# Graph message passing on one core: VectorE's late messages first, seeds and loads in another order, and a third of ScalarE's squares per unit

## The chip, the cores and the metric

The kernel is one program on one core of a Trainium2 chip. The core has TensorE (PE in the rows; its weight loads are PEld), VectorE (DVE), ScalarE (ACT), GpSimd (POOL) and SyncE (SP), and 16 DMA engines. The metric is the device time of one execution in microseconds; lower is better. The kernel is written by hand engine by engine: the order of each engine's instructions is the order of the program text, and engines wait for one another through semaphores (`wait_ge`).

## What is computed

```python
row, col = edge_index                      # src, dst: 5000 edges, dst sorted; 10000 nodes
edge_feature = silu(edge_rbf @ We1 + be1) @ We2 + be2      # (5000, 512)
msg = edge_feature * x[col]
agg = segment_sum(msg, row, num_segments=10000)
gnn = x + (silu(agg @ Wn1 + bn1) @ Wn2 + bn2)
out = layernorm(x + gnn)                   # over 512 features, no scale or shift
```

Nodes that no edge points to have `agg = 0`, so their output is the normalised row `x + row_half` with one shared row (`row_half` is half of what the two node layers make of zero). All matrix products are made of three products of high and low parts of the factors.

## The kernel before, in words

**Edge phase.** The 5000 edges are 40 tiles of 125, in `ROUNDS` = 10 rounds `m` of `J` = 4 tiles `j`. For tile n = 4m + j, TensorE adds 12 matmuls (`layer2`, L865, L866, L875) onto a bank of PSUM, `z_bank[n % 2]`, that ScalarE has filled with the bias row `be2` beforehand (`put_be2`, L624, the copy of L629, called "seed" here). VectorE multiplies the bank with the gathered row of `x` (`message`, L1152, L1158), and GpSimd scatters the message to its sorted place in `msg_rows` in DRAM (`scatter_msg`, L461). Seed n must wait for message n-2, since it refills that message's bank, and TensorE's tile n waits for seed n. Between tiles TensorE makes the hidden layer of the next round (`layer1`), which ScalarE turns into `act_hi` and `silu` (`hidden`, L617: two activations for each of four chunks) and VectorE into `act_lo` (`hidden_low`). The counting sort of the edges by `src` runs in small steps beside this (`sort_step`, `after_sort_slot`, `index_tables`).

**The last three tiles.** Tiles 37 to 39 are "late": their messages are also split into high and low parts (`split_late` on ScalarE, `low_late` on VectorE) and TensorE adds those that belong to the first node block itself (`add_late`, L1035), so that the load of the first block need not wait for their scatter. Their scatter (L471) counts on another semaphore, `late_out`.

**Base units.** Beside the edge phase every row of `x` is normalised as if no edge came to it, in `UNITS` = 20 units of 512 rows, a ring of four buffers `base`. The first `PLAIN` = 11 units belong to the edge phase. A unit has steps at fixed ticks (a tick is one tile; `STEP_TICK`, L57): load (SP), stats (tick 7 + 3u for unit u, VectorE), second (8 + 3u: VectorE and ScalarE), var (9 + 3u), pow (GpSimd), shift (VectorE), norm and late (12 + 3u and 13 + 3u: ScalarE, two tiles each, L678), store (SP). The variance of a tile is made either by VectorE (`bn_stats`, `bn_aggr`, L1232 and L1236) or by ScalarE (a square with an accumulator, `squares_of`, L652; VectorE then gives the sums, L1199, and the centre, L1208). In units below `PLAIN` ScalarE squares tiles 2 and 3, VectorE has tiles 0 and 1 (`by_squares`, L201). Each engine's `base_step(tick)` does whatever falls on that tick.

**Turn from edges to nodes.** After its last round SP waits for the landing of all scatters but the late ones (L381), loads the messages of the first node block in four column chunks (`load_msgs(0)`, L304, semaphores `first_in`), waits for them, loads base unit 11 (L344), stores base unit 8 (L319), and, once the late scatters have landed and `wn1_lo` is made (it lies in the same buffer), loads the second block's messages (`load_msgs(1)`, L310). GpSimd, behind its last scatter, gathers the own rows of node blocks 0 and 1 (`gather_own`, L493, four DMAs of 128 rows each) and at each later block m those of block m + 2.

**Node phase.** There are `BLOCKS` = 10 blocks of 512 sorted messages. TensorE turns them (`first_turned` L1041 for block 0, `turn_msgs` L1021 for the others), VectorE makes the segment sums as a scan (`scan`, L1448), and then the two node layers follow (`layer3` L1048, in block 0 partly as `first_hi` and `first_lo`; `layer4` L1080). TensorE has no other work here.

## Time and profile before

| | us |
|---|---|
| three runs before | 454.34 (median), 453.39, 458.20 |
| the profiled execution, its own time | 455.25 |
| its span, first to last instruction | 453.5 |
| PE busy in the span | 421.1 (93%) |
| DVE busy | 359.1 (79%) |
| ACT busy | 307.0 (68%) |
| POOL busy | 284.4 (63%) |
| mean granted TensorE clock | 0.979 of full speed |

In a timeline row the first number is the start and the second the length; "x4" is four instructions in a row; what stands in brackets is how long the engine had been idle before it and which event ended that. Matmuls of PE overlap: a row of 512 columns is 0.39 us long but the next starts 0.23 us later, so PE's pace is read from starts. A windows row has, for a stretch, each engine's busy time with the count of its instructions in brackets (PE, PEld, DVE, ACT, POOL), then the granted clock (1.00 is full), the DMA engines' busy share and GB/s.

### The profile page before, as it was taken

What the parts mean: (1) busy time and instruction counts of PE and PEld (TensorE: products, weight loads), DVE (VectorE), ACT (ScalarE), POOL (GpSimd) and SP (SyncE); (2) the same over time, 40 slices, a digit from 0 to 9 for tenths busy, and PEclk for the clock granted to TensorE, in tenths of its full rate; (3) what the DMA queues carried; (4) which work ended last, traced back from release to release, by engine and by line L of the source; (5) the groups of instructions that cost most, each with busy time, mean ns of one, the idle gap of its engine ahead of it and who ended that gap; (6) DMA issues with size and microseconds to landing.
All of it is one profiled execution on the core that took longest, in us unless ns stands there. A gap on an engine that the chain in (4) does not pass through costs nothing.

```text
span 453.5 us, 6535 instructions
## 1 busy us (share of the span) xinstructions
PE 421.1 (93%) x2076; PEld 339.2 (75%) x2076; DVE 359.1 (79%) x856; ACT 307.0 (68%) x561; POOL 284.4 (63%) x261
## 2 busy tenths in 40 slices
PE   6989999999999998687999999999999999999960
PEld 4767878888887786565888888888888888878850
DVE  2996789889999967666869797979889797968470
ACT  4653667978967897444495858586776868685720
POOL 6858368788888885372037475757574747462660
PEclk9999999999999999898999999999999999999995
DMA  7685679889999998599279858484846444211110
GB/s 231 181 302 157 145 217 247 224 301 333 274 334 304 368 284 243 173 304 359 104 215 400 291 160 269 150 269 151 269 152 226 148 152 133 88 73 58 49 75 37
DMA packets 47224, 95.79 MB, mean 211 GB/s; under 512 B 16769, under 2 KB 21121, under 8 KB 44374
## 3 DMA queue, kind: packets, MB, share of 16 engines
q1 hardware_dynamic: 19668, 50.59, 33.5%
q0 software_dynamic: 27104, 44.77, 31.9%
q8 instruction: 16, 0.26, 0.2%
q14 instruction: 18, 0.15, 0.1%
q10 hardware_dynamic: 418, 0.02, 0.1%
HBM read 59.00 MB, written 42.02 MB: 223 GB/s over the span
## 4 chain that ended last, share of the span: by engine, by line
PE 65%; DMA 15%; DVE 12%; issue 2%; ACT 2%; POOL 1%; SPq 0%; POOLq 0%; DVEq 0%
DMA out_rows<-base 8%; PE y_bank L1055 7%; PE y_bank L1060 7%; PE y_bank L1056 7%; PE z_bank L1088 5%; PE z_bank L1089 5%; PE z_bank L1093 5%; PE s_bank L1030 4%; DMA msgs<-msg_rows 4%; PE z_bank L865 3%; PE z_bank L866 3%; PE z_bank L875 3%; PE s_bank L1088 2%; PE s_bank L1093 2%; PE s_bank L1089 2%
## 5 line engine op out<-in xcount | busy, mean ns | idle before, releaser
L1131 DVE TENSOR_TENSOR act_lo<-silu,act_hi 128x500 fp32r<-128x500 f32 (+2 forms) x80 | 53.1, 678 | 43.4 <-ACT silu L781 36.8
L865 PE MATMUL z_bank<-we_lo,act_hi 128*125 128x512 f32 x160 | 65.3, 408 | 6.3 <-ACT z_bank L629 3.8
L436 POOL DMA_INDIRECT rows<-in_x,dst_int x40 | 54.1, 1352 | 15.3 <-issue 11.2
L866 PE MATMUL z_bank<-we_hi,act_hi 128*125 128x512 f32 x160 | 63.0, 394 | 0.0
L769 ACT ACTIVATE act_hi<-agg_T 128x512 fp32r<-128x512 f32 (+1 forms) x40 | 24.9, 623 | 55.5 <-DVE agg_T L1458 55.5
L678 ACT ACTIVATE base<-base,base_shift,base_rstd 128x512 f32<-128x512 f32 (+1 forms) x79 | 59.8, 812 | 3.9 <-DVE base_shift L1252 3.9
L476 POOL DMA_INDIRECT msg_rows<-rows,pos_int x37 | 48.2, 1304 | 20.6 <-issue 14.8
L1055 PE MATMUL y_bank<-act_hi,wn_lo 128*128 128x512 f32 (+1 forms) x152 | 59.3, 390 | 0.4 <-ACT silu L781 0.4
L1056 PE MATMUL y_bank<-act_hi,wn_hi 128*128 128x512 f32 (+1 forms) x152 | 59.0, 388 | 0.0
L503 POOL TENSOR_TENSOR base_rstd<-base_var,minus_half 128x4 f32<-128x4 f32 x20 | 25.7, 1285 | 49.3 <-DVE base_var L1247 49.1
L493 POOL DMA_INDIRECT rows<-in_x,own_index x40 | 42.0, 1050 | 17.2 <-issue 10.2
L558 POOL DMA_INDIRECT out_rows<-rows,store_index x40 | 42.7, 1068 | 15.6 <-issue 9.8
L1458 DVE TENSOR_TENSOR_SCAN agg_T<-mask,agg_T,s_bank 128x512 f32<-128x512 bf16 (+1 forms) x36 | 43.9, 1244 | 4.0 <-PE s_bank L1030 4.0
L510 POOL DMA_INDIRECT out_rows<-base,base_index x35 | 38.2, 1092 | 12.8 <-issue 9.4
L649 ACT ACTIVATE squares<-base,base_centre 128x512 bf16<-128x512 f32 (+1 forms) x57 | 40.6, 717 | 6.2 <-DVE base_centre L1208 5.4
L875 PE MATMUL z_bank<-we_hi,act_lo 128*125 128x512 f32 x160 | 44.0, 396 | 0.1
L1088 PE MATMUL z_bank<-wn_lo,act_hi 128*128 128x512 f32 (+1 forms) x108 | 43.6, 404 | 0.0
L1089 PE MATMUL z_bank<-wn_hi,act_hi 128*128 128x512 f32 (+1 forms) x108 | 42.4, 392 | 0.0
L865 PEld LDWEIGHTS z_bank<-we_lo,act_hi 128*125 128x125 f32 x160 | 29.7, 185 | 16.0 <-ACT z_bank L629 5.8
L1199 DVE SCALAR_TENSOR_TENSOR base<-base,row_half 128x512 f32<-128x512 f32 (+1 forms) x57 | 37.0, 685 | 5.3 <-DMA base<-in_x 5.3
L608 ACT ACTIVATE act_hi<-y_bank,be_col 128x500 fp32r<-128x500 f32 x38 | 25.7, 678 | 22.6 <-PE y_bank L845 16.1
L1060 PE MATMUL y_bank<-act_lo,wn_hi 128*128 128x512 f32 (+1 forms) x152 | 40.6, 389 | 0.0
(216 smaller groups left out, 1048.4 us busy)
## 6 DMA issues: line engine op xcount, KB each, us to landing
base<-in_x SPq DMA_DIRECT2D x19, 1024.0 KB, 8.2
out_rows<-base SPq DMA_DIRECT2D x11, 1024.0 KB, 11.2
msgs<-msg_rows SPq DMA_DIRECT2D x8, 1024.0 KB, 8.4
...
base<-in_L_gnn_We SPq DMA_DIRECT2D x4, 256.0 KB, 6.6
...
```

Of the source, the lines that this page charges most:

```text
L436: pool.indirect_dma_start(out=rows[0:RP, xd_slot(m), j, :], out_offset=None, in_=x, in_offset=bass.IndirectOffsetOnAxis(ap=dst_int[:, J * ...
L476: pool.indirect_dma_start(out=msg_rows[:, :], in_=rows[0:RP, xd_slot(m), j, :], in_offset=None, out_offset=bass.IndirectOffsetOnAxis(ap=po ...
L678: nc.scalar.activation(t, t, ACT.Identity, bias=base_shift[0:n, u % 2, k:k + 1], scale=base_rstd[0:n, u % 2, k:k + 1]).then_inc(s["base_ro ...
L865: pe.matmul(bank, hi[:, k, :], we2_lo[:, k, :], start=False, stop=False, skip_group_check=True)
L866: pe.matmul(bank, hi[:, k, :], we2_hi[:, k, :], start=False, stop=False, skip_group_check=True)
L875: mm = pe.matmul(bank, lo[:, k, :], we2_hi[:, k, :], start=False, stop=(k == C - 1), skip_group_check=True)
L1055: pe.matmul(bank, wn1_lo[:, k, w], act_hi[:, 0, k, e], start=(k == 0), stop=False)
L1056: pe.matmul(bank, wn1_hi[:, k, w], act_hi[:, 0, k, e], start=False, stop=False)
L1060: mm = pe.matmul(bank, wn1_hi[:, k, w], act_lo[:, 0, k, e], start=False, stop=(k == C - 1))
L1088: pe.matmul(bank, act_hi[:, 1, k, w], wn2_lo[:, k, :], start=(k == 0), stop=False)
L1089: pe.matmul(bank, act_hi[:, 1, k, w], wn2_hi[:, k, :], start=False, stop=False)
L1131: nc.vector.tensor_tensor(target, whole, high.bitcast(F32), ALU.subtract).then_inc(s[name], 1)
```

## The change

Line numbers of the changed kernel differ by a few; the rows of order below carry the numbers of their own kernel.

1. **Squares.** In units below 11 ScalarE squares tiles 1, 2 and 3, and VectorE has only tile 0 for `bn_stats` and `bn_aggr`. The scratch buffer of a square is `squares[k % 2]`, so the square of tile 3 waits until that of tile 2 is complete, counted on `base_square`.
2. **Seeds.** In the prologue ScalarE first makes the high parts of the first two chunks of `We2`, then `hidden_high(0, 0)`, and only then waits for `be2`; the second seed comes behind the four `hidden_high`. In each round seed `tick_of(m, 3)` moves ahead by one chunk of `hidden`, and seed `tick_of(m + 1, 0)` by one chunk.
3. **Late messages.** In the last round VectorE makes no base step after `tick_of(9, 0)` until its messages and the late low parts are done; `low_wn1(2)` stands ahead of `low_late(2)`. ScalarE makes `split_late(1)` ahead of the masks, and the squares of unit 10 behind `split_late(2)`.
4. **Loads.** SP issues `load_msgs(1)` ahead of the load of base unit 11 and the store of unit 8. GpSimd gathers the rows of block 0 only; those of block m + 1 come at block m.

```diff
         def by_squares(u):
-            return range(2 if u < PLAIN else 0, unit_tiles(u))
+            return range(1 if u < PLAIN else 0, unit_tiles(u))
...
@@ SP
             sp.wait_ge(first_in[C - 1], 16)
-            base_step(SECOND)
-            store_plain(PROMPT)
             sp.wait_ge(s["late_out"], 16 * LATE_TILES)
             sp.wait_ge(s["wn1_low"], C // 2)
             sp.wait_ge(s["wn1_low_pool"], C // 2)
             load_msgs(1)
+            base_step(SECOND)
+            store_plain(PROMPT)
...
@@ GpSimd
             gather_own(0)
-            gather_own(1)
...
-                if m + 2 < BLOCKS:
-                    gather_own(m + 2)
+                if m + 1 < BLOCKS:
+                    gather_own(m + 1)
...
@@ ScalarE
-                    need(act, "base_square", squares_before(u) + (2 if u >= PLAIN and tiles[0] else 0))
+                    need(act, "base_square", squares_before(u) + (tiles[0] - 1 if u < PLAIN else tiles[0]))
...
-                    squares_of(u, (2, 3), means_before(u) + 1)
+                    squares_of(u, (1, 2), means_before(u) + 1)
+                    squares_of(u, (3,), means_before(u) + 1)
...
-            act.wait_ge(s["be2_in"], 16)
-            put_be2(0)
-            put_be2(1)
             for c in range(2):
                 act.wait_ge(we2_in[c], 16)
                 nc.scalar.activation(we2_hi[:, c, :], we2_raw[:, c, :], ACT.Copy).then_inc(s["we_hi"], 1)
             act.wait_ge(s["be1_in"], 16)
-            for c in range(C):
-                hidden_high(0, c)
+            hidden_high(0, 0)
+            act.wait_ge(s["be2_in"], 16)
+            put_be2(0)
+            hidden_high(0, 1)
+            hidden_high(0, 2)
+            hidden_high(0, 3)
+            put_be2(1)
...
                     hidden(m + 1, 0)
+                put_be2(tick_of(m, 3))
+                if more:
                     hidden(m + 1, 1)
...
-                put_be2(tick_of(m, 3))
                 base_step(tick_of(m, 1))
                 if more:
                     hidden(m + 1, 2)
+                    put_be2(tick_of(m + 1, 0))
                     hidden(m + 1, 3)
...
-                put_be2(tick_of(m + 1, 0))
-                base_step(tick_of(m, 2))
+                if more:
+                    base_step(tick_of(m, 2))
...
                 if m == ROUNDS - 1:
+                    split_late(1)
                     copy_mask(0)
                     copy_mask(1)
...
-                    split_late(1)
                     split_late(2)
+                    base_step(tick_of(m, 2))
...
@@ VectorE
-                        for k in (2, 3, 0):
+                        for k in (1, 2, 3):
                             base_sum_of(u, k)
...
-                    base_sum_of(u, 1)
-                    for k in range(2):
...
+                    base_sum_of(u, 0)
+                    dve.wait_ge(s["base_added"], J * u + 4)
+                    nc.vector.bn_stats(base_stat[:, u % 2, 0, :], base[:, u % RING, 0, :]).then_inc(s["base_stats"], 1)
...
                 if m == ROUNDS - 1:
                     late_tables()
-                if m == 0:
-                    edge_hots(2)
-                base_step(tick_of(m, 1))
+                else:
+                    if m == 0:
+                        edge_hots(2)
+                    base_step(tick_of(m, 1))
...
-                base_step(tick_of(m, 2))
+                if more:
+                    base_step(tick_of(m, 2))
...
-                base_step(tick_of(m, 3))
+                if more:
+                    base_step(tick_of(m, 3))
...
+            low_wn1(2)
             low_late(2)
-            low_wn1(2)
+            for j in range(1, J):
+                base_step(tick_of(ROUNDS - 1, j))
```

VectorE, end of the edge phase, before. `rows<-z_bank0` is message 38, `rows<-z_bank1` message 39, the `act_lo<-rows` and `act_hi<-rows` subtractions are `low_late(0)` and `low_late(1)`; all else belongs to base unit 10 (and the shift of unit 9).

```order
L1199 SCALAR_TENSOR_TENSOR base,base_sum<-base,row_half 128x512 x2
L1203 TENSOR_TENSOR base<-base,row_half 128x512
L1208 TENSOR_SCALAR base_centre<-base_sum 128x2
L1210 TENSOR_SCALAR base_mv<-base_sum 128x2
L1158 TENSOR_TENSOR rows<-z_bank0,rows 125x512
L1203 TENSOR_TENSOR base<-base,row_half 128x512
L1232 BN_STATS base_stat<-base 128x6 x2
L1236 BN_AGGR base_mv<-base_stat 128x2 x2
L1252 SCALAR_TENSOR_TENSOR base_shift<-base_mv,base_rstd 128x4
L1131 TENSOR_TENSOR act_lo<-rows,we1_hi 125x512
L1131 TENSOR_TENSOR act_hi<-rows,we1_lo 125x512
L1158 TENSOR_TENSOR rows<-z_bank1,rows 125x512
```

The same place now:

```order
L1163 TENSOR_TENSOR rows<-z_bank0,rows 125x512
L1136 TENSOR_TENSOR act_lo<-rows,we1_hi 125x512
L1136 TENSOR_TENSOR act_hi<-rows,we1_lo 125x512
L1163 TENSOR_TENSOR rows<-z_bank1,rows 125x512
L1136 TENSOR_TENSOR wn1_lo<-msgs,wn1_hi 128x512
L1136 TENSOR_TENSOR act_hi<-rows,attr_T_hi 125x512
L1204 SCALAR_TENSOR_TENSOR base,base_sum<-base,row_half 128x512 x3
L1213 TENSOR_SCALAR base_centre<-base_sum 128x3
L1215 TENSOR_SCALAR base_mv<-base_sum 128x3
L1208 TENSOR_TENSOR base<-base,row_half 128x512
```

Both messages and the late low parts have moved ahead of unit 10, and the unit's first operation has three sums with an accumulator in place of two.

SP, from the end of the edge phase, before: the four chunks of `load_msgs(0)`, the load of base unit 11, the store of unit 8, `load_msgs(1)`, the row of flags.

```order
L304 DMA msgs<-msg_rows 128x4x128 x4
L344 DMA base<-in_x 128x4x512
L319 DMA out_rows<-base 128x2048
L310 DMA msgs<-msg_rows 128x4x512
L391 DMA same_rows<-attr 40x128
```

The same place now:

```order
L304 DMA msgs<-msg_rows 128x4x128 x4
L310 DMA msgs<-msg_rows 128x4x512
L344 DMA base<-in_x 128x4x512
L319 DMA out_rows<-base 128x2048
L391 DMA same_rows<-attr 40x128
```

The second block's messages have passed two transfers of 1 MB.

ScalarE, from round 8 into round 9, before: the norm of two tiles, two copies of `wn1`, the squares of unit 9, seed 37, a norm, seed 38.

```order
L689 ACTIVATE wn1_hi<-msgs 128x512 x2
L649 ACTIVATE squares,base_mv<-base,base_centre 128x512 x2
L629 ACTIVATE z_bank1<-be2_row 125x512
L678 ACTIVATE base<-base,base_shift,base_rstd 128x512 x2
L629 ACTIVATE z_bank0<-be2_row 125x512
```

The same place now:

```order
L689 ACTIVATE wn1_hi<-msgs 128x512 x2
L648 ACTIVATE squares,base_mv<-base,base_centre 128x512 x3
L628 ACTIVATE z_bank1<-be2_row 125x512
L678 ACTIVATE base<-base,base_shift,base_rstd 128x512 x2
L628 ACTIVATE z_bank0<-be2_row 125x512
```

The seed of the round's second tile keeps its place, and stands behind one more square.

## Rows read from the trace of the kernel before

**Rows 1.** The page, busy us (share of the span) and instructions.

```profile
PE 421.1 (93%) x2076; PEld 339.2 (75%) x2076; DVE 359.1 (79%) x856; ACT 307.0 (68%) x561; POOL 284.4 (63%) x261
```

**Rows 2.** Windows: late edge phase, and the late messages on PE.

```profile
110.00:140.00 30.00, 30.00 (x171) 24.22 (x170) 29.79 (x93) 23.63 (x43) 25.53 (x18) 1.00 0.97 321
...
188.60:191.90 3.30, 3.30 (x10) 2.56 (x9) 1.29 (x2) 1.75 (x3) 2.43 (x2) 0.52 0.84 235
```

**Rows 3.** Waits of PE, whole span: us in total, times, longest.

```profile
PE z_bank L865 <- ACT z_bank L629: 3.8, 5, 1.3
```

**Rows 4.** Timeline of PE: last edge tile, late messages, turn, block 0.

```profile
182.71 1.08 PE L875 MATMUL z_bank<-we_hi,act_lo 128*125 128x512 f32 x4
...
187.22 0.47 PE L1038 MATMUL s_bank<-act_lo,we_hi 125*128 125x512 f32 x1 [3.43 <-DVE act_lo L1131]
...
194.51 1.91 PE L1044 MATMUL s_bank<-ident,msgs 128*128 128x128 f32 x16
...
209.35 1.10 PE L1060 MATMUL y_bank<-act_lo,wn_hi 128*128 128x512 f32 x4
213.07 1.97 PE L1030 MATMUL s_bank<-ident,msgs 128*128 128x128 f32 x8 [2.62 <-DMA msgs<-msg_rows]
...
217.23 1.07 PE L1093 MATMUL z_bank<-wn_hi,act_lo 128*128 128x512 f32 x4
```

**Rows 5.** Timeline of PE: the same place in block 1.

```profile
237.45 1.08 PE L1060 MATMUL y_bank<-act_lo,wn_hi 128*128 128x512 f32 x4
...
241.09 0.85 PE L1093 MATMUL z_bank<-wn_hi,act_lo 128*128 128x512 f32 x3
```

**Rows 6.** Timeline of VectorE at the end of the edge phase.

```profile
181.76 0.69 DVE L1199 SCALAR_TENSOR_TENSOR base<-base,row_half 128x512 f32<-128x512 f32 x1 [2.65 <-DMA base<-in_x]
...
183.74 0.68 DVE L1158 TENSOR_TENSOR rows<-z_bank,rows 125x512 f32<-125x512 f32 x1
...
187.59 0.68 DVE L1158 TENSOR_TENSOR rows<-z_bank,rows 125x512 f32<-125x512 f32 x1
```

**Rows 7.** Timeline of SP's DMA issues at the turn.

```profile
186.15 2.26 SPq L304 DMA_DIRECT2D msgs<-msg_rows  x4
194.86 0.37 SPq L344 DMA_DIRECT2D base<-in_x  x1
...
197.01 0.36 SPq L310 DMA_DIRECT2D msgs<-msg_rows  x1
```

**Rows 8.** SP's longest wait at 170 to 215 us, and median us to landing.

```profile
SPq L381 <- DMA msg_rows<-rows,pos_int: 12.1, 1, 12.1
...
msgs<-msg_rows SPq DMA_DIRECT2D x4, 256.0 KB, 6.8
```

**Rows 9.** Timeline of GpSimd: last late scatter, first of eight gathers.

```profile
189.17 1.57 POOL L471 DMA_INDIRECT msg_rows<-rows,pos_late  x1 [2.64 <-DVE rows L1158]
191.05 1.02 POOL L493 DMA_INDIRECT rows<-in_x,own_index  x1 [0.30 <-issue]
```

**Rows 10.** Groups of instructions, 100 to 180 us: busy us, mean ns.

```profile
L1232 DVE BATCH_NORM_STATS2 base_stat<-base 128x6 f32<-128x512 f32 x12 | 7.7, 678 | 0.0
```

**Rows 11.** Timeline of ScalarE: four squares of a later unit.

```profile
248.70 0.71 ACT L649 ACTIVATE squares<-base,base_centre 128x512 bf16<-128x512 f32 x1
...
249.40 0.71 ACT L649 ACTIVATE squares<-base,base_centre 128x512 bf16<-128x512 f32 x1
...
250.30 0.72 ACT L649 ACTIVATE squares<-base,base_centre 128x512 bf16<-128x512 f32 x1
```

**Rows 12.** Timelines of ScalarE and PE: seed 17 and its tile.

```profile
89.08 0.60 ACT L629 ACTIVATE z_bank<-be_row 125x512 f32<-125x512 f32 x1
...
89.98 0.39 PE L865 MATMUL z_bank<-we_lo,act_hi 128*125 128x512 f32 x1
```

**Rows 13.** Timelines of ScalarE and PE: first seeds, first counts.

```profile
8.57 1.12 ACT L629 ACTIVATE z_bank<-be_row 125x512 f32<-125x512 f32 x2 [3.33 <-DMA be_row<-in_L_gnn_be]
...
33.38 0.64 PE L883 MATMUL s_bank<-is_lo,is_hi 125*80 125x128 bf16 x8 [0.55 <-DVE is_lo L1134]
```

13 lines of the change are left out of this document (4 added, 9 removed).

## The prediction

> **What bounds the kernel now.** I read the page first: TensorE is busy for 421.1 of 453.5 us [rows 1], so it bounds nearly all of the kernel, and a change that touches the other engines can only win back places where TensorE stands. The windows come second. At 110 to 140 us TensorE is busy for all 30.00 us at full clock, VectorE for 29.79 and ScalarE for 23.63, with the DMA engines at 0.97 [rows 2]: VectorE has no room left, ScalarE has a fifth, and yet TensorE does not stand. Third, TensorE's waits and its timeline, for the places where it does. They are of four kinds.
>
> - Seeds in the edge phase: 3.8 us in five waits [rows 3].
> - The end of the edge phase: the last edge tile's final four matmuls start at 182.71 and end at 183.79, and the late messages start at 187.22 after 3.43 us in which TensorE waited for VectorE's low parts [rows 4]. After that stand the granted clock was 0.52, the lower of its two levels (1.2 instead of 2.4 GHz), from 188.6 to 191.9: ten matmuls started in 3.30 us, 0.33 us each, and at full clock a column of 512 starts every 0.23 us, so the slow clock took about 10 x 0.10 = 1.0 us, 1.5 us if the ten took 0.38 [rows 2].
> - The turn, whose first transposes start at 194.51 [rows 4].
> - Block 0: after the `layer3` matmuls that start at 209.35 TensorE waits for the second block's messages until 213.07, and the first low matmuls of `layer4` start at 217.23 [rows 4].
>
> From there on TensorE runs without a wait to 425 us, and what is won before is carried to the end.
>
> **The sum, part by part.** All of it is made against the profiled execution, 455.25 us (span 453.5), which is 0.9 us above the median of the three runs, 454.34.
>
> *The second block's messages.* In block 1, where nothing is waited for, the same stretch lasts from 237.45 to 241.09, 3.64 us [rows 5]; in block 0 it lasted from 209.35 to 217.23, 7.88 us [rows 4]. The difference, 4.24 us, is the wait and the slow clock behind it. Before, `load_msgs(1)` is issued at 197.01, behind the load of unit 11 at 194.86 and the store of unit 8, and beside eight own-row gathers that start at 191.05 [rows 7, 9]; it lands 16 us later. Now its issue still waits for the first block's load and for `wn1_lo`, whose last piece stands behind VectorE's first scan, so it can be issued only as much earlier as the turn itself is. But nothing of 1 MB is ahead of it, and the last four of what were twelve gathers by then come a block later. The first block's four chunks landed in a median of 6.8 us [rows 8]. With 1 MB in place of 0.25 MB I take 9 us, and it is there at 205 to 206, 3 us ahead of its use. I take the whole 4.2 us. Bounds: 0, if it still lands as late, and 4.4.
>
> *The late messages.* VectorE stood 2.65 us for the landing of unit 10, made its sums, and got to message 38 at 183.74 and to message 39 at 187.59 [rows 6], though TensorE had finished tile 38 near 180.2 (the end of tile 39 less its 12 matmuls at 0.23 us and 0.7 us of masks between the two) and tile 39 at 183.79. Now message 38 needs nothing but tile 38 and is done at 180.9; the two low parts (0.6 us each, as the pace of message rows) end near 182.2, message 39 at 184.5, the last low part at 185.8. ScalarE's share (`split_late(1)`, two masks, the flags) fits before 183. So the late messages start at 183.9 instead of 187.2, 3.3 us earlier, take 24 x 0.23 = 5.5 us, and end at 189.4 instead of 194.3. What is late next is the first block's load. It is issued at 186.15, when SP's wait of 12.1 us for the scatters before the late ones ends [rows 7, 8]; the last of these scatters hangs on message 36 and on the traffic of unit 10's load and unit 7's store, none of which the change moves. Its first chunk lands near 186.15 + 6.8 = 193.0, and all four had landed by 194.86 [rows 7]. In addition the own-row gathers now start close behind message 39, near 186.3 instead of 191.05 [rows 9], and run beside it. I take the first chunk at 193.3, so the turn begins 1.2 us earlier than at 194.51, and charge 0.5 us for the slow clock after the new stand of TensorE (189.4 to 193.3). That leaves 0.7 us. Bounds: a loss of 2 us (gathers ahead of the load) and a gain of 3 (the load itself leaves earlier).
>
> A rule of the Trainium skill bears on this, page "DMA: Bandwidth & Descriptors", section "Issuing engines are not separate DMA queues": transfers started by different engines run on the same 16 DMA engines and interleave. The row agrees as far as it goes (the DMA engines are at 0.97 while two queues feed them [rows 2]). By the rule the gathers slow the first block's load from the first byte; the result that this would give is the third rival below.
>
> *VectorE.* Eleven times one `bn_stats` (two start 0.60 us apart; the group has 678 ns busy each [rows 10]) and one `bn_aggr` (0.1 us) go: 11 x 0.7 = 7.7 us less. The added accumulator costs nothing that starts show. Since TensorE stood for no VectorE work at 110 to 140 us, this is worth nothing there. I take 0. Bounds 0 and 1 us, the latter for transfers that get away earlier.
>
> *ScalarE.* Eleven times one square: 0.70 us from start to start, and the third waits until the second is complete. A later unit shows what such a wait adds: squares start at 248.70 and 249.40, and the next, which waits in the same way, at 250.30 [rows 11], so 0.20 more. In all 0.90 us a unit. It matters where squares stand just ahead of the seed of a round's second tile, which the change does not move. Seed 17 starts at 89.08, is done at 89.63, and its tile starts at 89.98 [rows 12]: 0.35 us of room. ScalarE was busy without a gap from the squares at 84.8 to this seed, so here TensorE will stand 0.55 us. By the same reading of the other round starts, unit 5's squares cost 0.1 (at 125 us), units 6 and 7 0.2 and 0.3 (at 142 and 157), unit 9's 0.3 (at 173 to 177): 1.5 us in all. But the 0.8 of them behind 132 us fall into the time before 193.3 in which TensorE now stands anyway, since the load's issue hangs on transfers. On the path: 0.65. Bounds 0 and 3. The earlier seeds of third and fourth tiles gain nothing here; they already had room, except seed 4 (below).
>
> *Prologue.* ScalarE stood 3.33 us for `be2` until 8.57 [rows 13]. Now the two copies of `We2` fill this if their chunks have landed by then, which the trace does not show; it shows only that they had by 9.6. Bounds 0 and 1.3 us; I take 0.6, the middle. Seed 4 is one chunk (1.1 us) earlier, and would end a wait of 1.3 us at 28 us, the longest of [rows 3]. That is worth nothing: at 33.38 TensorE waits for VectorE's one-hots [rows 13], and VectorE is busy without a gap from 17.5 to there.
>
> *The node phase.* The load of unit 11 and the store of unit 8 now come behind `load_msgs(1)`, near 196 instead of 194.86. VectorE needs the load at 206.3 minus what is won, so 9 us remain. I take 0. Gathering one block ahead leaves a whole block (24 us) for a transfer. 0.
>
> Sum: -4.2 - 0.7 - 0.6 + 0.65 = -4.9 us, so 455.25 becomes 450.4, and against the median of the runs 449.4.
>
> **Rivals.**
>
> 1. *More is won*: with 7.7 us less on VectorE, norms, stores and loads of the base units get away earlier from 130 us on, the scatters land earlier, and so does the first block's load. For it: VectorE at 29.79 of 30. Against it: the DMA engines at 0.97. The turn then wins 3 us instead of 0.7, the prologue 1.3: 449.4 - 3.0 = 446.4.
> 2. *The second block's messages still come late*: the transfers that it passed had been issued only 2 us ahead of it, and eight gathers are still about. Then the stand at 210 stays, 4.2 us come back, and the result is 453.6. For it: 16 us of landing against 6.8 for a small one. Against it: 4 MB were moved beside it, now 3 at most, and it is first in its queue.
> 3. *The gathers starve the first block's load*, by the interleaving above. The first chunk comes 2 us later than in the old kernel (196.5), the second block's messages are then still in time, and the result is 449.4 + 0.7 + 2 + 0.5 = 452.6.
> 4. *Slower: ScalarE becomes the bound of the edge phase.* The place is the square of tile 3 with its wait, ahead of the seeds and of the hidden layer's activations. Its price is 0.90 x 11 = 9.9 us less the 4.9 + 0.65 = 5.55 gained elsewhere: 454.3 + 4.4 = 458.7. It decides from the point where ScalarE has no gap left between two units, so that each third square delays the next seed. Against it: 23.63 of 30 busy, plus 0.90 in 13.3 us is 25.7 of 30.
>
> **How the numbers follow.** My forecast has 0.50, rival 1 0.20, rivals 2 and 3 0.12 each, rival 4 0.06. The range reaches from 445.5 (rival 1 with the bound of 4.4) to 453.8 (rival 2), and leaves out rival 4 and the outer part of rival 1. One per cent, about what a measurement of this kernel can tell from no change, is 4.5 us: below 449.8 is faster. My forecast is just beyond this line; with its own spread of about 2 us it gives 0.28 to faster and 0.22 to the same. With rival 1 faster gets 0.48, with rivals 2 and 3 the same gets 0.46, and 0.01 of rival 4, whose 458.7 is just short of one per cent above 454.34; the rest of rival 4, a price a little above the one worked out, is slower: 0.05.
>
> **What would show it.** Right: message 39 before 185, the late messages on TensorE from 184, a new stand before the first transposes, ended by the DMA of the messages; no stand between the last L1060 of block 0 and the first turn, and this stretch at 3.7 us; a stand of half a microsecond for a seed near 90. Wrong: a first chunk after 194.5, a turn of block 1 that still waits for its DMA, seeds that make TensorE stand for over 6 us in all, or VectorE standing for unit 11 near 205.

## The result, and the profile after

The changed kernel takes 452.2 us (median of 13 runs, 451.29 to 453.59), the kernel before 454.49 beside it. The ratio is 0.9944 with a 95% interval of 0.9925 to 0.9963: 2.5 us less (1.7 to 3.4), by the bound of one per cent no difference. A second measurement gave 452.08 and the same 0.9944 (0.9919 to 0.9969). The forecast was 449.4, that is 4.9 us less. The profiled execution took 452.74 us, span 451.0.

The page, beside [rows 1]: VectorE lost 2.5 us of busy time and 11 instructions, ScalarE gained 8.6 us, and TensorE has the same work and the same 93%. The 2.5 us are a third of the 7.7 that the prediction took off VectorE.

```profile
PE 420.4 (93%) x2076; PEld 338.4 (75%) x2076; DVE 356.6 (79%) x845; ACT 315.6 (70%) x583; POOL 285.6 (63%) x261
```

TensorE's timeline of the changed kernel at the places of [rows 4] and, from 228.97 on, behind [rows 5]:

```profile
8.96 0.50 PE L870 MATMUL z_bank<-we_lo,act_hi 128*125 128x512 f32 x1 [0.28 <-ACT z_bank L628]
...
31.54 0.64 PE L888 MATMUL s_bank<-is_lo,is_hi 125*80 125x128 bf16 x8 [0.64 <-DVE is_lo L1139]
...
158.41 0.49 PE L870 MATMUL z_bank<-we_lo,act_hi 128*125 128x512 f32 x1 [1.90 <-ACT z_bank L628]
...
177.20 0.49 PE L870 MATMUL z_bank<-we_lo,act_hi 128*125 128x512 f32 x1 [1.84 <-ACT z_bank L628]
...
185.55 1.08 PE L880 MATMUL z_bank<-we_hi,act_lo 128*125 128x512 f32 x4
186.47 0.40 PE L1043 MATMUL s_bank<-act_lo,we_hi 125*128 125x512 f32 x1
...
191.98 1.91 PE L1049 MATMUL s_bank<-ident,msgs 128*128 128x128 f32 x16
195.52 0.47 PE L1074 MATMUL y_bank<-act_hi,wn_lo 128*128 128x512 f32 x1 [1.63 <-ACT act_hi L774]
...
208.69 1.10 PE L1065 MATMUL y_bank<-act_lo,wn_hi 128*128 128x512 f32 x4
...
212.35 1.08 PE L1098 MATMUL z_bank<-wn_hi,act_lo 128*128 128x512 f32 x4
...
228.97 0.51 PE L1060 MATMUL y_bank<-act_hi,wn_lo 128*128 128x512 f32 x1 [0.89 <-ACT silu L786]
...
239.06 0.50 PE L1098 MATMUL z_bank<-wn_hi,act_lo 128*128 128x512 f32 x1 [0.85 <-DVE act_lo L1136]
```

Read against the kernel before, this is a ledger. The first edge tile starts at 8.96 instead of 11.42, and the matmuls behind the one-hots at 31.54 instead of 33.38 [rows 13]: 1.8 us ahead. The last four matmuls of the edge phase start at 185.55 instead of 182.71 [rows 4]: 2.8 us behind, so the edge phase lost 4.7 us. Two of the stands in which it did so are there, 1.90 and 1.84 us for seeds. The late messages then follow with no stand (186.47, 3.43 before), the first transposes come at 191.98 instead of 194.51 and do not wait for their messages. The last L1065 group of block 0 starts at 208.69 (L1060 before, 209.35), and the low matmuls of `layer4` at 212.35 instead of 217.23: the stretch took 3.66 us against 7.88, the stand for the second block's messages is gone and TensorE is 4.9 us ahead. From there to the steady pace half of that is given back; the two longest stands on the way are 0.89 and 0.85 us, the first ended by ScalarE, the second by VectorE. The rest, 2.5 us, is carried to the end.

One caution on this ledger: the execution of the kernel before that was profiled was late at the turn. Three kernels of the experiments below (e4, e5, e6) leave the edge phase and the late messages as they were, and they begin the first transposes at 190.25 to 191.10, not at 194.51. Against them the changed kernel's 191.98 is a loss, of 0.9 to 1.7 us.

SyncE's issues (the first block's load, the second's, unit 11), to be read beside [rows 7]:

```profile
184.18 2.05 SPq L304 DMA_DIRECT2D msgs<-msg_rows  x4
195.46 0.36 SPq L310 DMA_DIRECT2D msgs<-msg_rows  x1
195.87 0.51 SPq L344 DMA_DIRECT2D base<-in_x  x1
```

VectorE's timeline of the same kernel, where it waits for unit 11:

```profile
209.06 0.69 DVE L1204 SCALAR_TENSOR_TENSOR base<-base,row_half 128x512 f32<-128x512 f32 x1 [3.30 <-DMA base<-in_x]
```

The second block's messages are issued 1.5 us earlier than before and first in the queue. Unit 11's load behind them lands 13.2 us after its issue (195.87 to 209.06), and VectorE stands 3.30 us for it.

### The profile page after: what moved, and what is told of

Read it like the earlier page. It is cut to its first block, busy times and chain, and to the rows that moved or that the text cites. A ratio compares the mean times of both kernels' runs of the same rounds, so it can differ in the third digit from the quotient of the medians.

```text
span 451.0 us, 6557 instructions
## 1 busy us (share of the span) xinstructions
PE 420.4 (93%) x2076; PEld 338.4 (75%) x2076; DVE 356.6 (79%) x845; ACT 315.6 (70%) x583; POOL 285.6 (63%) x261
## 4 chain that ended last, share of the span: by engine, by line
PE 65%; ACT 11%; DVE 10%; DMA 7%; issue 4%; POOL 2%; POOLq 0%; SPq 0%; ACTq 0%; DVEq 0%
PE y_bank L1060 6%; PE y_bank L1065 6%; PE y_bank L1061 6%; PE z_bank L870 5%; PE z_bank L880 5%; PE z_bank L871 5%; PE z_bank L1098 4%; PE z_bank L1093 4%; PE z_bank L1094 4%; PE s_bank L1035 3%; DMA base<-in_x 3%; PE s_bank L1093 2%; ACT squares L648 2%; PE s_bank L1098 2%; PE s_bank L1094 2%
## 5 line engine op out<-in xcount | busy, mean ns | idle before, releaser
L476 POOL DMA_INDIRECT msg_rows<-rows,pos_int x37 | 53.3, 1439 | 21.2 <-issue 15.5
L436 POOL DMA_INDIRECT rows<-in_x,dst_int x40 | 55.3, 1383 | 13.9 <-issue 11.2
L1060 PE MATMUL y_bank<-act_hi,wn_lo 128*128 128x512 f32 (+1 forms) x152 | 59.4, 391 | 1.3 <-ACT silu L786 1.3
L503 POOL TENSOR_TENSOR base_rstd<-base_var,minus_half 128x4 f32<-128x4 f32 x20 | 21.8, 1088 | 57.2 <-DVE base_var L1248 57.0
L648 ACT ACTIVATE squares<-base,base_centre 128x512 bf16<-128x512 f32 x68 | 48.5, 717 | 6.8 <-DVE base_centre L1213 4.9
L1204 DVE SCALAR_TENSOR_TENSOR base<-base,row_half 128x512 f32<-128x512 f32 x68 | 43.7, 685 | 3.3 <-DMA base<-in_x 3.3
L1065 PE MATMUL y_bank<-act_lo,wn_hi 128*128 128x512 f32 (+1 forms) x152 | 40.6, 389 | 0.0
L784 ACT ACTIVATE act_hi<-y_bank,bn_col 128x512 fp32r<-128x512 f32 (+1 forms) x40 | 27.1, 677 | 17.7 <-PE y_bank L1065 13.2
```

Source lines behind the costliest of these rows:

```text
L436: pool.indirect_dma_start(out=rows[0:RP, xd_slot(m), j, :], out_offset=None, in_=x, in_offset=bass.IndirectOffsetOnAxis(ap=dst_int[:, J * ...
L476: pool.indirect_dma_start(out=msg_rows[:, :], in_=rows[0:RP, xd_slot(m), j, :], in_offset=None, out_offset=bass.IndirectOffsetOnAxis(ap=po ...
L648: return nc.scalar.activation(squares[0:n, unused, :], t, ACT.Square, bias=centre, scale=-ROOT, accum_out=mv)
L1060: pe.matmul(bank, wn1_lo[:, k, w], act_hi[:, 0, k, e], start=(k == 0), stop=False)
L1065: mm = pe.matmul(bank, wn1_hi[:, k, w], act_lo[:, 0, k, e], start=False, stop=(k == C - 1))
```

## The experiments

Each line is a kernel of its own. "Tile 39" is when TensorE starts the last four matmuls of the edge phase, those of tile 39, "layer3 of block 0" and "of block 2" when the first matmul of `layer3` starts there; all three are of the profiled execution, whose own time is in the last column. From block 2 on no kernel has a stand. A ratio is against the runs of the kernel before in the same series, whose medians were 454.49 (the changed kernel), 454.39 (e1 to e4), 454.63 (a1 to a6) and 455.0 us (e5, e6, b1, the changed kernel again).

| kernel | median us | ratio to before (95%) | tile 39 | layer3 of block 0 | block 0 to block 2 | profiled us |
|---|---|---|---|---|---|---|
| before | 454.49 | 1 | 182.71 | 204.59 | 46.48 | 455.25 |
| changed | 452.2 | 0.9944 (0.9925-0.9963) | 185.55 | 203.93 | 44.59 | 452.74 |
| changed, again | 452.08 | 0.9944 (0.9919-0.9969) | 185.18 | 202.62 | 44.61 | 451.45 |
| e1, third square alone | 456.24 | 1.0051 (1.0023-1.0079) | 185.08 | 205.68 | 44.48 | 454.35 |
| e2, seeds alone | 454.6 | 1.0006 (0.9982-1.003) | 182.25 | 200.53 | 50.03 | 454.75 |
| e3, late messages alone | 454.54 | 1.0013 (0.9994-1.0032) | 182.91 | 202.05 | 48.04 | 454.3 |
| e4, loads and gathers alone | 450.59 | 0.993 (0.9902-0.9958) | 182.80 | 200.34 | 44.52 | 449.06 |
| e5, gathers alone | 451.27 | 0.992 (0.9886-0.9953) | 182.93 | 201.43 | 49.39 | 455.04 |
| e6, SyncE's order alone | 449.99 | 0.9898 (0.9861-0.9935) | 182.58 | 200.53 | 47.38 | 452.1 |
| a1, changed with two squares | 450.59 | 0.9907 (0.9882-0.9932) | 182.53 | 200.27 | 44.52 | 448.99 |
| a2, changed, unit 11 first | 451.64 | 0.9938 (0.9914-0.9963) | 184.94 | 202.38 | 44.45 | 451.02 |
| a3, changed, own scratch | 453.0 | 0.9959 (0.9935-0.9984) | 186.59 | 203.79 | 44.79 | 452.77 |
| a6, changed, narrow squares | 451.57 | 0.9934 (0.991-0.9958) | 185.75 | 203.18 | 43.22 | 450.59 |
| b1, a1 with early squares | 448.87 | 0.9867 (0.9827-0.9907) | 184.17 | 201.01 | 43.71 | 448.91 |

An interval is about two to four tenths of a per cent to either side, 0.9 to 1.8 us, so the ratios tell e1 from all the others and b1 from the changed kernel, but not a1 from e4. A trace shows one execution, and not always the usual one: the profiled time is 3.8 us above the median in e5, 2.1 above it in e6, and 1.9 below it in e1. The executions also differ from the start: in the kernels that leave the prologue alone, TensorE's first matmul behind the one-hots starts at 33.04 (e6) to 34.27 (e5), so about 1 us of a difference in the column "tile 39" can be that alone. And the 204.59 of the kernel before is late for its order, as said above: e4, e5 and e6 have 200.34 to 201.43.

### One part at a time, from the kernel before

**e1**, the third square alone:

```diff
-            return range(2 if u < PLAIN else 0, unit_tiles(u))
+            return range(1 if u < PLAIN else 0, unit_tiles(u))
...
-                    squares_of(u, (2, 3), means_before(u) + 1)
+                    squares_of(u, (1, 2), means_before(u) + 1)
+                    squares_of(u, (3,), means_before(u) + 1)
```

> The kernel before with the third square alone (VectorE's bn_stats, bn_aggr of tile 1 go to ScalarE as an accumulating square with its wait). Theory from the two traces: ScalarE is full from 145 to 180 us and the seeds that it writes come late, so TensorE's last edge tile ends 3 to 4.5 us later; the first block's load can only follow it in part, and the time is 456 to 458 us. Rival, the prediction's own term: 0.65 us, behind 132 us hidden, so 454.5 to 455.5 us.

Measured: 456.24 us, 2.3 us more than before (1.0 to 3.6). TensorE's stands in it, which answer to [rows 3] and [rows 12]:

```profile
90.79 0.50 PE L866 MATMUL z_bank<-we_lo,act_hi 128*125 128x512 f32 x1 [0.50 <-ACT z_bank L629]
...
143.24 0.50 PE L866 MATMUL z_bank<-we_lo,act_hi 128*125 128x512 f32 x1 [1.21 <-ACT z_bank L629]
...
158.90 0.50 PE L866 MATMUL z_bank<-we_lo,act_hi 128*125 128x512 f32 x1 [0.77 <-ACT z_bank L629]
...
176.72 0.49 PE L866 MATMUL z_bank<-we_lo,act_hi 128*125 128x512 f32 x1 [1.56 <-ACT z_bank L629]
...
230.60 0.50 PE L1056 MATMUL y_bank<-act_hi,wn_lo 128*128 128x512 f32 x1 [0.79 <-ACT silu L782]
...
240.70 0.50 PE L1094 MATMUL z_bank<-wn_hi,act_lo 128*128 128x512 f32 x1 [0.84 <-DVE act_lo L1132]
```

The stand for seed 17 that the prediction worked out is there, 0.50 against 0.55 us, and by the waits of TensorE from 33 to 187 us the stands for seeds grew from 2.5 to 4.0 us, by the 1.5 that it had summed (though not where it had put them: the stand near 158 is as long as before, those near 143 and 176 grew by 0.6 and 0.8). Tile 39 comes 2.4 us later than before, so 0.9 us more went elsewhere in the edge phase. The medians say 2.3 us, and the expectation of 456 to 458 holds at its lower end; 0.65 us lies outside the interval. How the loss reaches the end this trace does not show. It is one of the quick executions of e1 (454.35), and in it the order of loads, though not changed, worked out well: the load of unit 11 left at 191.43, the second block's messages only at 200.70, and TensorE used them at 211.36 without a stand. Block 0 to block 2 took 44.48 us, and this execution ended 0.9 us before the profiled one of the kernel before. The last two lines matter later: with unit 11's load in its old place and no wait of VectorE for it in block 0, the two stands of block 1 are already there.

**e2**, the seeds alone:

```diff
-            act.wait_ge(s["be2_in"], 16)
-            put_be2(0)
-            put_be2(1)
...
+            hidden_high(0, 0)
+            act.wait_ge(s["be2_in"], 16)
+            put_be2(0)
...
-                put_be2(tick_of(m + 1, 0))
```

> The kernel before with the seeds alone moved (in the prologue the two seeds behind the first high halves, in the rounds the seed of tile 3 ahead of the second high half and the seed of the next round's tile 0 ahead of the fourth). Theory: the first edge tile starts 1.8 to 2.5 us earlier and the one-hots end 1.8 us earlier, which the whole edge phase keeps: 452.3 to 453 us. Rival, the prediction's term of 0.6 us: 453.9 us, or nothing, where the chain of transfers before the first block's load does not move with TensorE: 454.4 us.

Measured: 454.6 us, no difference. Its stands:

```profile
31.60 0.64 PE L886 MATMUL s_bank<-is_lo,is_hi 125*80 125x128 bf16 x8 [0.63 <-DVE is_lo L1137]
...
156.65 0.50 PE L868 MATMUL z_bank<-we_lo,act_hi 128*125 128x512 f32 x1 [1.11 <-ACT z_bank L629]
...
173.90 0.49 PE L868 MATMUL z_bank<-we_lo,act_hi 128*125 128x512 f32 x1 [1.48 <-ACT z_bank L629]
...
211.14 1.97 PE L1033 MATMUL s_bank<-ident,msgs 128*128 128x128 f32 x8 [4.77 <-DMA msgs<-msg_rows]
```

It is 1.8 us ahead at the one-hots (31.60 against 33.38), but at tile 39 only 0.5 us: the seed stands at 156.65 and 173.90 are 1.11 and 1.48 us, where the kernel before has 0.77 and 0.74. That what those seeds stand behind on ScalarE does not move with TensorE would explain it; no run tests this alone. `layer3` of block 0 starts 4 us earlier than in the profiled execution of the kernel before, but that is not the seeds' doing: e4 and e6, without them, have the same 200.34 and 200.53 against 200.53 here. And then all of it is lost: the stand for the second block's messages is 4.77 us instead of 2.62. They were issued 4.1 us earlier (192.91 for 197.01) and landed only 1.9 us earlier. The theory falls, and the last rival's time, 454.4, is right.

**e3**, the late messages alone:

```diff
-                base_step(tick_of(m, 1))
...
+            low_wn1(2)
             low_late(2)
-            low_wn1(2)
+            for j in range(1, J):
+                base_step(tick_of(ROUNDS - 1, j))
```

> The kernel before with the late messages alone moved (VectorE makes them ahead of unit 10's base steps, ScalarE splits the second ahead of unit 10's squares). Theory: late scatters end 1 us earlier, TensorE has no stand of 3.4 us before the late messages and transposes the first block 1 to 2.5 us earlier; the second block's load follows later work as before and stays late, so most of it is lost in the stand of 4.2 us at the second block: 453.5 to 454.5 us. Rival: the time follows the first block's start, 452 to 453 us.

Measured: 454.54 us, no difference.

```profile
183.82 0.40 PE L1040 MATMUL s_bank<-act_lo,we_hi 125*128 125x512 f32 x1
...
193.10 1.40 PE L1046 MATMUL s_bank<-ident,msgs 128*128 128x128 f32 x8 [2.73 <-DMA msgs<-msg_rows]
...
211.93 0.47 PE L1032 MATMUL s_bank<-ident,msgs 128*128 128x128 f32 x1 [4.03 <-DMA msgs<-msg_rows]
```

The late messages follow at once (183.82), and The first two of the first block's four chunks were there when TensorE came for them, at 189.34. Then it waits 2.73 us for the third, and 4.03 us for the second block's load. As expected, each stand that goes is handed to the next load.

**e4**, the loads and gathers alone (all of the cut below), **e5** GpSimd's gathers alone (its second and third part), **e6** SyncE's order alone (its first part):

```diff
-            base_step(SECOND)
-            store_plain(PROMPT)
             load_msgs(1)
+            base_step(SECOND)
+            store_plain(PROMPT)
...
             gather_own(0)
-            gather_own(1)
...
-                if m + 2 < BLOCKS:
-                    gather_own(m + 2)
+                if m + 1 < BLOCKS:
+                    gather_own(m + 1)
```

> The kernel before with the loads alone reordered (second block's messages ahead of unit 11's load and the store of unit 8; GpSimd gathers one block ahead, not two). Prediction's term: the stand of 4.2 us at the second block goes and nothing comes in its place, 450.3 us. Theory from the two traces: half of it is given back, since unit 11's load then lands 13 us after its issue and VectorE, then ScalarE, are late in the second block: 451.9 to 452.8 us.

> The kernel before with GpSimd's gathers alone changed (one block ahead, not two: 8 gathers fewer between 188 and 207 us, of 256 KB each). Theory: these gathers share the transfer engines with the second block's messages, whose load took 16 us; the changed kernel with unit 11's load first still had no stand for the messages. So the stand at the second block goes with the gathers alone, TensorE stands there under 1 us, and the time is 451 to 452 us, as with all loads reordered. Rival: the order on SyncE's queue is what counts, the stand stays over 2.5 us and the time is 454 us or more.

> The kernel before with SyncE's order alone changed (messages of the second block ahead of unit 11's load and unit 8's store; the gathers two blocks ahead as before). Theory of the gathers: the messages still land late, the stand stays at 1.5 us or more, and the time is 453.5 to 454.5 us. Rival, the queue's order: the stand goes, 451 to 452 us.

Measured: 450.59, 451.27 and 449.99 us. Each of the two edits alone wins as much as both, within the intervals, and at least as much as the whole change. e4's own 3.2 us (1.9 to 4.5) agree with the 4.2 that the prediction gave the loads, and its time with the 450.3 by that term, not with the 451.9 to 452.8 of the theory from the traces. What that theory named is there (unit 11's load landed 12.5 us after its issue, VectorE stood 3.64 us for it, TensorE 1.11 and 0.49 us in block 1), at a smaller price.

What e6 was expected to be is wrong: with all twelve gathers still about, the messages land in time when they are first in SyncE's queue. What gives way instead is unit 11's load behind them, for which VectorE stands 6.49 us (its timeline in e6), and TensorE 1.59 for VectorE; and this execution is one of the two slower of six (452.10, the other four 449.61 to 450.06):

```profile
208.85 0.69 DVE L1199 SCALAR_TENSOR_TENSOR base<-base,row_half 128x512 f32<-128x512 f32 x1 [6.49 <-DMA base<-in_x]
```

SyncE's queue shows why the order counts. The last number is the time from issue to landing, for the load of unit 11 and the store of unit 8, in the kernel before:

```profile
base<-in_x SPq DMA_DIRECT2D x1, 1024.0 KB, 8.7
out_rows<-base SPq DMA_DIRECT2D x1, 1024.0 KB, 11.6
```

And in e6:

```profile
base<-in_x SPq DMA_DIRECT2D x1, 1024.0 KB, 14.4
out_rows<-base SPq DMA_DIRECT2D x1, 1024.0 KB, 17.3
```

In the kernel before, the messages were third, issued 2.2 us behind unit 11's load, and took 16.1 us. In e6 they were first and were used 12.2 us after their issue without a stand (194.06, 206.22), and the two transfers behind them took 5.7 us more than before. In e1 the order was the old one, but the messages left 9.3 us behind unit 11's load, and were used 10.7 us after their issue, without a stand, beside the same twelve gathers. So what is still under way ahead of the messages in SyncE's own queue decides in these three.

What the gathers do is less clear. e5's expectation speaks of eight gathers fewer; it is four, eight instead of twelve between 188 and 207 us. The profiled execution of e5 is one of its slower ones (455.04; of the eleven runs in its ratio seven lie between 449.59 and 451.46, four between 452.94 and 456.01), and it still has the stand, 4.11 us at 211.38: the messages took 15.6 us, against 16.1 before. That the two groups of runs are this stand absent and present fits its size, but only one execution was seen. a2 below, with fewer gathers, unit 11's load ahead and only the store moved behind, had the messages within 12.9 us and no stand. The transfer engines are busy in any case; the windows of the kernel before (columns: stretch, us, then busy us and instructions of PE, PEld, DVE, ACT, POOL, granted clock, DMA share, GB/s):

```profile
200.00:204.00 4.00, 4.00 (x16) 2.74 (x16) 2.69 (x5) 2.77 (x5) 3.48 (x4) 1.00 0.99 366
...
208.00:212.00 4.00, 2.45 (x11) 1.66 (x9) 0.91 (x2) 2.47 (x5) 0.00 (x0) 1.00 0.95 375
```

The transfer engines are at 0.95 to 1.01 from 200 to 212 us, while the messages are under way. That less in front brings them in time is seen in traces; that less beside does is not, though e5's median says that it is worth 3.6 us (2.1 to 5.2). Both together win no more than one.

### Parts undone, from the changed kernel

**a1**, two squares a unit again, all else as changed (the diff of e1 the other way round):

> The changed kernel with two squares a unit as before; seeds, late messages and loads stay changed. Theory: the third square costs 2.3 to 4 us (the kernel before with it alone took 0.5% more), so this one takes 448 to 450 us against 452.2 of the changed kernel. Rival, the prediction's own price: 0.65 us, 451.5 us.

Measured: 450.59 us, ratio 0.9907, so the third square costs 1.7 us by the ratios (0.3 to 3.1; the two were measured in different series). Between the profiled executions it is 3.0 us at tile 39 and 3.7 at the end; with the repeated changed kernel, 2.7 and 2.5. The forecast 0.65 us is inside the interval of the medians, and far under what the traces show. TensorE's windows of the changed kernel behind the stand at 158.41, and of this one there, show a part of the price that had not been thought of. The changed kernel:

```profile
158.00:161.20 3.20, 2.79 (x9) 2.19 (x10) 3.17 (x11) 1.07 (x3) 1.49 (x1) 0.72 1.06 263
161.20:164.60 3.40, 3.40 (x20) 2.63 (x19) 2.70 (x7) 2.93 (x9) 1.36 (x1) 0.76 0.98 377
```

And a1:

```profile
158.00:165.00 7.00, 7.00 (x39) 5.54 (x38) 5.82 (x17) 5.39 (x12) 3.45 (x3) 1.00 1.02 309
```

In the changed kernel the granted clock was 0.72 and 0.76 over these 6.6 us, a mixture of the full 2.4 and the lower 1.2 GHz, after a stand of 1.90 us at 158.41. In a1 TensorE stood 1.09 us at that place, in e1 0.77, and the clock stayed at 1.00. From before this stand (the final four matmuls of tile 32, 155.41 in the changed kernel and 154.74 in a1) to behind the slow stretch (tile 34, 166.44 and 163.39) the changed kernel falls back from 0.67 to 3.05 us behind a1. The longer stand is 0.8 us of that, the slow clock the other 1.6.

But the length of the stand does not decide what the clock does. a6 (below) has the same stand at the same place, and a1 has one as long four tiles later:

```profile
159.05 0.50 PE L870 MATMUL z_bank<-we_lo,act_hi 128*125 128x512 f32 x1 [1.91 <-ACT z_bank L628]
```

```profile
174.18 0.49 PE L869 MATMUL z_bank<-we_lo,act_hi 128*125 128x512 f32 x1 [1.88 <-ACT z_bank L628]
```

Behind both the granted clock stayed at 1.00. In b1, whose edge phase is a1's, the clock behind the same 1.88 us was 0.53 from 175 to 178 us. So the 1.6 us belong to the executions in which the clock fell (the changed kernel, its repetition, a2 and a3), not to the third square as such; without them it still lost 2.5 us in a6 (from the one-hots to tile 39, 153.2 us against 150.7 in a1). And the stand for seed 37 is as long with two squares as with three, once the seeds have moved: 0.74 before, 1.56 in e1, 1.48 in e2, 1.88 in a1, 1.84 in the changed kernel.

How the stand came to be is on ScalarE's timeline of the changed kernel:

```profile
150.05 0.71 ACT L648 ACTIVATE squares<-base,base_centre 128x512 bf16<-128x512 f32 x1
...
150.95 0.72 ACT L648 ACTIVATE squares<-base,base_centre 128x512 bf16<-128x512 f32 x1
...
154.43 2.93 ACT L678 ACTIVATE base<-base,base_shift,base_rstd 128x512 f32<-128x512 f32 x4
...
157.76 0.59 ACT L628 ACTIVATE z_bank<-be_row 125x512 f32<-125x512 f32 x1
160.49 0.72 ACT L648 ACTIVATE squares<-base,base_centre 128x512 bf16<-128x512 f32 x1 [2.13 <-DVE base_centre L1213]
```

The third square (150.95) moves everything behind it in the queue by 0.9 us, the hidden layer's activations, the four normalizations that take 2.9 us, and last seed 33 at 157.76, which was at 156.70 before. TensorE had no more of a lead to lose there: it already stood 0.77.

**a3**, a scratch slice for the third square, so that ScalarE does not wait on itself:

```diff
-                            square(base[0:n, u % RING, k, :], n, k % 2, base_centre[0:n, u % 2, k:k + 1],
+                            square(base[0:n, u % RING, k, :], n, (k - 1 if u < PLAIN else k % 2), base_centre[0:n, u % 2, k:k + 1],
...
-                    squares_of(u, (1, 2), means_before(u) + 1)
-                    squares_of(u, (3,), means_before(u) + 1)
+                    squares_of(u, (1, 2, 3), means_before(u) + 1)
```

> The changed kernel with a scratch slice of its own for the third square, so that the three squares of a unit of the edge phase follow each other without ScalarE's wait on itself. The wait was 0.20 us by the trace, 11 times, 2.2 us of ScalarE. Theory, ScalarE is full from 145 to 180 us: four or five of these waits lie there, 0.8 to 1 us are won, 451.3 us. Rival, the square itself of 0.70 us is the price and the wait is small beside it or hidden: 452.2 us within 0.3.

Measured: 453.0 us, no gain. The wait itself is gone, the three squares start 0.70 and 0.71 us apart:

```profile
138.07 0.73 ACT L648 ACTIVATE squares<-base,base_centre 128x512 bf16<-128x512 f32 x1
...
138.77 0.73 ACT L648 ACTIVATE squares<-base,base_centre 128x512 bf16<-128x512 f32 x1
...
139.48 0.72 ACT L648 ACTIVATE squares<-base,base_centre 128x512 bf16<-128x512 f32 x1
...
161.99 0.72 ACT L648 ACTIVATE squares<-base,base_centre 128x512 bf16<-128x512 f32 x1 [2.38 <-DVE base_centre L1212]
```

But ScalarE was not as full from 145 to 180 us as the theory had it. It still waits 2.38 us for VectorE's means at 161.99 (2.13 at 160.49 in the changed kernel, the last line further up). That the 0.2 us saved ahead go into this wait fits; it is not shown for each unit. TensorE's stands for seeds sum to 5.4 us, as in the changed kernel. The theory's 451.3 falls, and the rival is nearer (452.2 within 0.3; it was 453.0).

**a2**, unit 11's load ahead of the messages again:

```diff
-            load_msgs(1)
             base_step(SECOND)
+            load_msgs(1)
             store_plain(PROMPT)
```

> The changed kernel with unit 11's load ahead of the second block's messages again (the store of unit 8 and the gathers stay behind). Theory one, VectorE's stand of 3.30 us for that load is what gave 2.4 us back: the stand shrinks and the time falls by 1 us or more, to 451 us or less, if the messages still come in time. Theory two, ScalarE is the late one in the second block (it has no gap from 221.3 to 236.6 us in the trace), since the kernel before with the third square alone had no such stand of VectorE and the same two stands of TensorE there (0.79 and 0.84 us): the stands of TensorE near 229 and 239 us stay, and the time is 452 us or, with the messages late again, up to 454 us.

**a6**, unit 11's four squares over 64 of 512 columns, which leaves 448 columns out of the variance of these rows, so that it is a kernel for its time alone:

```diff
-                return nc.scalar.activation(squares[0:n, unused, :], t, ACT.Square, bias=centre, scale=-ROOT, accum_out=mv)
+                return nc.scalar.activation(squares[0:n, unused, 0:t.shape[-1]], t, ACT.Square, bias=centre, scale=-ROOT, accum_out=mv)
...
-                            square(base[0:n, u % RING, k, :], n, k % 2, base_centre[0:n, u % 2, k:k + 1],
+                            square(base[0:n, u % RING, k, 0:(64 if u == PLAIN else H)], n, k % 2, base_centre[0:n, u % 2, k:k + 1],
```

> The changed kernel with unit 11's four squares over 64 of the 512 columns (the variance of these rows is then of 64 columns alone). ScalarE is relieved of some 1.7 us between 221.8 and 224.9 us and nothing else changes. Theory two (ScalarE late in the second block): TensorE's stands near 229 and 239 us, 0.89 and 0.85, fall to 0.3 or less together and the time falls by 1.2 to 2 us, to 450.2 to 451 us. Theory one (VectorE late behind unit 11's load): VectorE has no gap from 209 to 228 us, its times do not move, and the time stays at 452.2 us.

Measured: a2 451.64, a6 451.57 us; the medians do not tell either from 452.2, the traces do. In a2 VectorE does not wait for the load at all, nor TensorE for the messages, and TensorE's stands in block 1 remain. TensorE in a2:

```profile
227.31 0.51 PE L1060 MATMUL y_bank<-act_hi,wn_lo 128*128 128x512 f32 x1 [0.70 <-ACT silu L786]
...
237.41 0.50 PE L1098 MATMUL z_bank<-wn_hi,act_lo 128*128 128x512 f32 x1 [0.85 <-DVE act_lo L1136]
```

In a6 VectorE still waits for the load:

```profile
207.84 0.69 DVE L1204 SCALAR_TENSOR_TENSOR base<-base,row_half 128x512 f32<-128x512 f32 x1 [2.83 <-DMA base<-in_x]
```

but on TensorE the first stand is gone, and the second 0.54:

```profile
236.96 0.50 PE L1098 MATMUL z_bank<-wn_hi,act_lo 128*128 128x512 f32 x1 [0.54 <-DVE act_lo L1136]
```

From block 0 to block 2 a6 takes 43.22 us, the changed kernel 44.59, a2 44.45, e1 44.48. So what gives the time back in block 1 is ScalarE's work there, not the load. The timeline of ScalarE in the changed kernel shows it from 219 us:

```profile
220.11 0.63 ACT L774 ACTIVATE act_hi<-agg_T 128x512 fp32r<-128x512 f32 x1 [3.68 <-DVE agg_T L1464]
221.28 0.63 ACT L774 ACTIVATE act_hi<-agg_T 128x512 fp32r<-128x512 f32 x1 [0.54 <-DVE agg_T L1464]
221.82 0.71 ACT L648 ACTIVATE squares<-base,base_centre 128x512 bf16<-128x512 f32 x1
...
224.85 1.51 ACT L678 ACTIVATE base<-base,base_shift,base_rstd 128x512 f32<-128x512 f32 x2
...
227.67 0.67 ACT L784 ACTIVATE act_hi<-y_bank,bn_col 128x512 fp32r<-128x512 f32 x1
```

Behind the last split of the sums (221.28) stand four squares, half a normalization and two squares of output rows, 5.8 us in all, and only then block 1's first update (227.67). In the kernel before that update came at 230.37, 2.7 us later, but TensorE was 4.9 us later. The difference, 2.2 us, had been hidden under the stand for the messages (and the slow clock behind it).

### A version from it

**b1**, a1 with these squares ahead of the last two splits, where ScalarE had waited 3.68 us for VectorE's scan:

```diff
+                if m == 0:
+                    base_step(tick_of(m, 3, True))
                 if m + 1 < BLOCKS:
                     split_agg(m + 1, 2)
                     split_agg(m + 1, 3)
-                base_step(tick_of(m, 3, True))
+                if m:
+                    base_step(tick_of(m, 3, True))
```

> The version with two squares, seeds, late messages and loads as changed, and with ScalarE's squares of unit 11 (and the second half of unit 10's normalization) moved ahead of the two last splits of the second block's sums, into the 3.68 us in which ScalarE waits for VectorE's scan. ScalarE is then 4 us less behind at the second block's first update. Theory: TensorE's stands near 225 and 235 us (1.10 and 0.47 in the version without the move) fall to 0.3 or less, and the time is 1.2 to 1.8 us less than the 450.6 us of that version: 448.8 to 449.4 us. Rival: the splits come 0.7 us late and TensorE then waits for them instead, 450.6 us or more.

> The changed kernel once more, beside the three others on one chip: 452.2 us, ratio 0.9944 within 0.002.

Measured: 448.87 us, 0.9867 (0.9827 to 0.9907), the fastest median here, 6.0 us under the kernel before by the ratio, and 3.2 under the changed one that ran on the same chip. The stands of block 1 are all but gone (0.33 and 0.17 us are left, where 0.3 or less together was expected; block 0 to 2: 43.71 against 44.52 in a1). Against a1 itself the intervals overlap, and the two were measured in different series, so of the 1.7 us between the medians the traces bear out 0.8. b1's profiled time gives even that back, by the slow clock behind 175 us told above.

The changed kernel again gave 452.08 us and 0.9944, as expected.

## Why the prediction was right or wrong

**The number.** 452.2 us is inside the range of 445.5 to 453.8, and 4.9 us forecast against 2.5 measured is the right direction at half the size. That it is not further off is in part luck: the loads, one of four terms, carry all of the win, two others were worth nothing, and the fourth cost about three times its price. The lower end of the range also does not come out of its own terms: rival 1's 446.4 with the bound of 4.4 in place of 4.2 is 446.2, not 445.5.

**The bound, right.** TensorE had no stand from block 2 on in any kernel, and what was won before was carried to the end.

**The second block's messages, right, but not all of it kept.** The stretch was forecast at 3.6 to 3.7 us and took 3.66, and TensorE turned the messages without a wait. Alone the loads won 3.2 us (1.9 to 4.5) where 4.2 was taken. Two steps were wrong within it. The sum rested on both edits at once, the queue and the gathers; the gathers alone win 3.6 us, the order alone 4.6, and together no more than either. And the sum did not ask whose work the stand had covered. It compared block 0 with block 1 of the kernel before, where ScalarE had had the stand to catch up in. Where a stall goes, the engine that is late next is ScalarE, by 2.2 us.

**The node phase, wrong in its number, harmless in its effect.** "9 us remain, I take 0": the load took 13.2 us and VectorE stood 3.30. That was named as a sign of being wrong, and it was one. But a2 took the stand away and the time stayed.

**ScalarE's third square, the term of the sum that failed.** 1.5 us of stands were worked out, 0.65 on the path. Measured were 2.3 us (1.0 to 3.6) alone and 1.7 (0.3 to 3.1) within the change, 2.7 to 3.0 by the traces at tile 39. The sum of the stands was right for the square alone: 2.5 to 4.0 us in e1, 0.50 at seed 17 for the 0.55. What failed is the step "the 0.8 of them behind 132 us fall into the time before 193.3 in which TensorE now stands anyway". It needed a stand of TensorE ahead of the first transposes, and there was none in the changed kernel and one of 0.34 us in its repetition: their first transposes started at 191.98 and 192.12, because the load had landed by then and TensorE itself was late. Two sizes were missing as well: together with the moved seeds the stands grew to 5.4 us, not 4.0, and the slow clock behind the longest, 1.6 us in this trace, was in no term.

**VectorE.** 7.7 us of busy time were to go, and 2.5 went (3.9 between a1 and the changed kernel). The mean of its additions with an accumulator rose from 685 ns in the kernel before to 715 in e1, which is 2 us of the gap; the rest is open. Since TensorE did not wait for it, the term of 0 stands.

**The late messages, 0.7 us forecast, 0 alone** (0.3 us less to 1.5 more). In e3 the mechanism is as forecast, message 39 at 184.03 and the matmuls from 183.82 without a stand, and then the wait for the first block's load, 2.73 us. In the changed kernel three of the signs for being right are missing: message 39 came at 186.67 and not before 185, the late messages started at 186.47 and not from 184, and there was no new stand before the first transposes, as TensorE came late. The 3.43 us of the kernel before that it was measured against was also one execution's: where that order was kept, the stand was 1.36 in e2, 0.70 in e4, 1.41 in e5 and 0.96 in e6. And what such a gain is worth once the loads are in time can be read from a1, which is e4 with the seeds and the late messages moved as well: `layer3` of block 0 starts at 200.27 and 200.34, block 0 to block 2 takes 44.52 in both, and the profiled times are 448.99 and 449.06. In these executions the two changes are worth nothing.

**The prologue, 0.6 forecast, 1.8 at 31.5 us, 0 at the end** (e2). The copies of `We2` filled the gap wholly. "VectorE's one-hots decide" was right in effect. What failed is the premise that a gain ahead of 130 us reaches the end: most of it is lost at the seeds from 141 to 177 us, and the rest at the second block's messages.

**The rivals.** None came true alone. Rival 4 was right in its place, the square of tile 3 ahead of a seed, and in its direction; its price was 9.9 us and 1.7 to 2.3 were measured, as ScalarE kept gaps (rows such as the 2.13 us at 160.49). Rival 3 is refuted: the gathers did not make the first block's load late. TensorE turned its first chunks at 191.98 in the changed kernel and at 189.34 in e3, where the first gather started at 187.47, and not after 196.5. The rule of the Trainium skill weighed there (page "DMA: Bandwidth & Descriptors", section "Issuing engines are not separate DMA queues") is that transfers started by GpSimd and by SyncE run on the same engines and interleave. The traces agree as far as they go: the DMA share was 0.95 to 1.01 while both queues were at work, and fewer gathers made the kernel faster (e5). That SyncE's load came in earlier for it was not seen; in e5's trace it took 15.6 us for 16.1.

The sum of the parts measured alone is +2.3 +0.3 +0.6 -3.2 = 0.0 us, the change as a whole is -2.5. The five intervals, 0.9 to 1.3 us each, make 2.4 together (the root of the sum of their squares), so this difference is at the edge of what chance can give. One thing that fits it is that in the kernel before, an edge phase that ends earlier only lengthens the stand for the messages (2.62 before, 4.77 in e2, 4.03 in e3), so parts measured there do not add; but the pair a1 and e4 shows no gain from seeds and late messages. That was not settled.
